# Turning the down products of a dense mixture of experts, with the token weights spread over the partitions

## The diff under test

The first 15 of the 16 down products are turned: `w2` is the stationary operand and the 256 tokens of the half stream past it, in two tasks of two inner blocks each (`up` and `gelu` are cut in two as well). The answer then has the features on the partitions, so a token's weight must lie along the free dimension, the same on every partition. The weights are transposed to 8 rows, written to a buffer in device memory, and read back broadcast to 128 partitions by two transfers per half. VectorE multiplies each answer by its row and adds it to an accumulator. The accumulator is transposed back on TensorE (`acc_back`) and added to `x` (`acc_add`), once per half. The sixteenth down product keeps its old form. The split of the inputs moves from VectorE to GpSimd for all experts but the first of each half. The split of `w1` becomes eight tasks, its low part takes the place of `w1`, and the broadcast weights take the place of `kd`. The table of priorities is replaced as a whole.

```diff
+        add("w1_part", 0, "POOL", 1.9, ("w1_part", 0, e - 1) if e else ("d_norm", 1), e=e)
...
+        if u:
+            add("acc_back", 0, "PE", 0.5, ("product", 0, E1 - 1), frees=(("e_add", 1),))
+            add("acc_add", 0, "DVE", 0.45, ("acc_back", 0), ("b2_add", 0))
...
+        add("rows_in", u, "IO", 5.0, ("weightsT_copy", u))
...
+            maker = "DVE" if e == 0 else "POOL"
...
-            add("up", u, "PE", 1.42, ("x_lo", u, e), earlier("up", 1), e=e, frees=(earlier("gelu", 1), ("prob", UNITS - 1)))
-            add("gelu", u, "ACT", 1.6, ("up", u, e), earlier("down", 2), ("table", 0), e=e)
-            add("down", u, "PE", 1.8, ("gelu", u, e), e=e, frees=(earlier("answers", 2), ("e_xT", HALVES - 1) if i == LAST else None))
-            add("answers", u, "DVE", 0.65, ("down", u, e), ("weights", u), earlier("answers", 1) if e else ("b2_add", u), e=e)
...
+            if i == LAST:
+                add("acc_back", u, "PE", 0.5, ("product", u, e - 1), frees=(("e_add", 1), ("acc_add", 0)))
+                add("acc_add", u, "DVE", 0.45, ("acc_back", u), ("b2_add", u))
+                add("down", u, "PE", 1.87, ("gelu_b", u, e), e=e, frees=(earlier("product", 2), ("e_xT", HALVES - 1)))
+                add("answers", u, "DVE", 0.65, ("down", u, e), ("acc_add", u), e=e)
+                continue
+            add("down_a", u, "PE", 0.86, ("gelu_a", u, e), earlier("down_b", 1), e=e,
+                frees=(earlier("product", 2),))
+            add("down_b", u, "PE", 0.86, ("gelu_b", u, e), ("down_a", u, e), e=e)
+            add("product", u, "DVE", 0.84 if e else 0.42, ("down_b", u, e), ("product", u, e - 1) if e else ("rows_in", u), e=e)
...
+    weight_rows = chip.kd[:].rearrange("p b j k -> p (b j k)").rearrange("p (u e n) -> p u e n", u=HALVES, e=E1)
+    acc, product = xT, qT[:, 0, :]
...
+    ROWS = (slice(0, 2), slice(2, E1))
+    token_weights = nc.dram_tensor("token_weights", (HALVES, E1, HALF), F32, kind="Internal").ap()
...
+        for u in both:
+            sp.wait_ge(combT_sb[u].sem, combT_sb[u].at(1))
+            sp.dma_start(token_weights[u], combT[:, u, :]).then_inc(written[u].sem, 16)
+            sp.wait_ge(written[u].sem, written[u].at(16))
+            for part, experts in enumerate(ROWS):
+                sp.dma_start(weight_rows[:, u, experts, :],
+                             token_weights[u:u + 1, experts, :].broadcast_to([P, len(range(E1)[experts]), HALF])
+                             ).then_inc(rows_in[u][part].sem, 16)
...
-                nc.tensor.transpose(bank_r[:, 0:P], comb_w[:, u, :], chip.ident[:]).then_inc(combT_ps[u].sem, 1)
+                for t in range(TPH):
+                    last = nc.tensor.transpose(bank_r[0:E1, t * P:(t + 1) * P], comb_w[:, u, t, :], chip.ident[:])
+                last.then_inc(combT_ps[u].sem, 1)
...
+            elif what in ("down_a", "down_b"):
+                e, i = rest[0], u * E1 + rest[0]
+                part = "ab".index(what[-1])
+                if part == 0:
+                    if i >= 2:
+                        pe.wait_ge(y_used.sem, y_used.at(i - 1))
+                pe.wait_ge(h_ready.sem, h_ready.at(i * M + 2 * part + 2))
+                for m in (2 * part, 2 * part + 1):
+                    last = nc.tensor.matmul(bank_y[i % 2][:, 0:HALF], chip.w2[:, e * M + m, :], h[:, i % 2, m, :],
+                                            start=(m == 0), stop=(m == M - 1), skip_group_check=True)
+                last.then_inc((y_ps if part else h_half_used).sem, 1)
+            elif what == "acc_back":
+                pe.wait_ge(e_added[1].sem, e_added[1].at(1))
+                if u:
+                    pe.wait_ge(x_done.sem, x_done.at(1))
+                pe.wait_ge(acc_ready.sem, acc_ready.at(u + 1))
+                for t in range(TPH):
+                    last = nc.tensor.transpose(bank_b[:, t * P:(t + 1) * P], acc[:, u, t * P:(t + 1) * P], chip.ident[:])
+                last.then_inc(acc_ps.sem, 1)
...
+            elif what in ("x_hi", "x_lo") and rest[0]:
...
+                    nc.gpsimd.tensor_copy(fT_hi[:, i % 2, :], fT_e[:, i % 2, :]).then_inc(x_high.sem, 1)
...
+                    nc.gpsimd.tensor_tensor(fT_lo[:, i % 2, :], fT_e[:, i % 2, :], fT_hi[:, i % 2, :].bitcast(F32),
+                                            ALU.subtract).then_inc(x_split.sem, 1)
...
+            elif what == "product":
+                e, i = rest[0], u * E1 + rest[0]
+                for part, experts in enumerate(ROWS):
+                    if e == experts.start:
+                        dve.wait_ge(rows_in[u][part].sem, rows_in[u][part].at(16))
+                dve.wait_ge(y_ps.sem, y_ps.at(i + 1))
+                nc.vector.tensor_tensor(product if e else acc[:, u, :], bank_y[i % 2][:, 0:HALF], weight_rows[:, u, e, :],
+                                        ALU.mult).then_inc(y_used.sem, 1)
+                dve.wait_ge(y_used.sem, y_used.at(i + 1))
+                if e:
+                    last = nc.vector.tensor_tensor(acc[:, u, :], acc[:, u, :], product, ALU.add)
...
```

More of the change, by code:

```diff
@@ L84, in signal @@
         def signal(name):
-            return Signal(*free.pop())
+            return Signal(*free.pop()) if free else Signal(self.nc.alloc_semaphore("back_" + name), 0)
         return signal
@@ L115, in done, with one_home @@
         self.eng.wait_ge(self.sem, self.k)
+def one_home(nc, ctx, earlier, later):
+    with nc.sbuf_tensor(*earlier) as first:
+        pass
+    return first, ctx.enter_context(nc.sbuf_tensor(*later))
 class Chip:
@@ L165, in __init__ @@
         self.rb = sb("rb", [P, E1])
-        self.b2 = sb("b2", [P, TPH, D])
+        self.b2 = sb("b2", [P, D])
         sem = lambda name: ctx.enter_context(nc.semaphore(name))
@@ L1058 @@
 LAST = HALVES * E1 - 1
-EXPERTS = "x_e", "x_hi", "x_lo", "up", "gelu", "down", "answers"
+EXPERTS = ("x_e", "x_hi", "x_lo", "up_a", "up_b", "gelu_a", "gelu_b", "down_a",
+           "down_b", "down", "product", "answers", "w1_part")
 copied_on = lambda k: "ACT" if k % 4 == 3 else "DVE"
@@ L1090, in back_order @@
         add("q_copy", u, "ACT", 0.45, ("q", u))
+    for e in range(E1):
+        add("w1_part", 0, "POOL", 1.9, ("w1_part", 0, e - 1) if e else ("d_norm", 1), e=e)
     for k in range(UNITS):
@@ L1147, in back_order @@
         add("weights", u, "DVE", 0.2, ("weight_tanh", u))
-        add("weightsT", u, "PE", 0.12, ("weights", u), ("best", u))
+        add("weightsT", u, "PE", 0.24, ("weights", u), ("best", u))
         add("weightsT_copy", u, "ACT", 0.3, ("weightsT", u))
+        add("rows_in", u, "IO", 5.0, ("weightsT_copy", u))
         add("b2", u, "PE", 0.43, ("weightsT_copy", u))
@@ L1262, in stage_back @@
                               "combT_sb", "b2_ps", "b2_added"))
-    x_scaled, x_high, x_split, w1_high, w1_split = (sem(n) for n in ("x_scaled", "x_high", "x_split", "w1_high", "w1_split"))
+    x_scaled, x_high, x_split, w1_split = (sem(n) for n in ("x_scaled", "x_high", "x_split", "w1_split"))
+    h_half_used = sem("h_used")
     h_ps, h_ready, y_ps, y_used, x_done = (sem(n) for n in ("h_ps", "h_s", "y_ps", "y_used", "x_done"))
+    x_first, acc_ready, acc_ps = (sem(n) for n in ("x_first", "acc_ready", "acc_ps"))
     dve_steps, pool_steps = sem("dve"), sem("pool")
@@ L1267, in stage_back, with answer_bank, wait_split @@
     taps = lambda c, k: chip.weight("conv_w")[:, c * TAPS + k:c * TAPS + k + 1]
-    def answer_bank(i, t):
-        bank = bank_last if i == HALVES * E1 - 1 and t else bank_y[i % 2]
-        return bank[:, t * D:(t + 1) * D]
+    def answer_bank(t):
+        return (bank_last if t else bank_y[LAST % 2])[:, 0:D]
+    ROWS = (slice(0, 2), slice(2, E1))
+    written = [Signal(chip.x_in[u], 16) for u in both]
+    rows_in = [[Signal(sem, 16) for sem in (chip.ctxT_in[u], chip.w_in[u])] for u in both]
+    token_weights = nc.dram_tensor("token_weights", (HALVES, E1, HALF), F32, kind="Internal").ap()
+    def wait_split(eng, i):
+        if i % E1:
+            eng.wait_ge(x_split.sem, x_split.at(i - i // E1))
+        else:
+            eng.wait_ge(x_first.sem, x_first.at(2 * (i // E1) + 2))
     @block.sync
@@ L1448, in _ @@
                 pe.wait_ge(comb_ready[u].sem, comb_ready[u].at(1))
-                nc.tensor.transpose(bank_r[:, 0:P], comb_w[:, u, :], chip.ident[:]).then_inc(combT_ps[u].sem, 1)
+                for t in range(TPH):
+                    last = nc.tensor.transpose(bank_r[0:E1, t * P:(t + 1) * P], comb_w[:, u, t, :], chip.ident[:])
+                last.then_inc(combT_ps[u].sem, 1)
             elif what == "b2":
                 pe.wait_ge(combT_sb[u].sem, combT_sb[u].at(1))
-                nc.tensor.matmul(bank_r[:, HALF:2 * HALF], combT[:, u, :], chip.b2[:].rearrange("p t d -> p (t d)"),
-                                 start=True, stop=True).then_inc(b2_ps[u].sem, 1)
-            elif what == "up":
-                e, i = rest[0], u * E1 + rest[0]
[L1456 to L1464, removed]
@@ new lines, in _ @@
```

(128 more changed lines are left out.)

25 lines of the change are left out of this document (14 added, 11 removed), and 33 rows, old and new, of the table PRIORITY.

## The program it belongs to

```python
normed = _layernorm(hidden_states, rn_g, rn_b)
logits = (jnp.einsum('bld,ed->ble', normed, router_w) + router_b).astype(jnp.float32)
top_w, top_idx = jax.lax.top_k(logits, K)
top_w = jax.nn.softmax(top_w, axis=-1)
onehot = jax.nn.one_hot(top_idx, E, dtype=top_w.dtype)
combine = jnp.einsum('blke,blk->ble', onehot, top_w)
out = jnp.zeros_like(hidden_states)
for e in range(E):
    h = _layernorm(hidden_states, ln_g[e], ln_b[e])
    h = jax.nn.gelu(jnp.einsum('bld,di->bli', h, w1[e]) + b1[e], approximate=False)
    h = jnp.einsum('bli,id->bld', h, w2[e]) + b2[e]
    out = out + combine[..., e:e + 1] * h
```

## Where the time went without the edit

| what | value |
| --- | --- |
| median of 3 runs | 215.79 us (215.21 to 231.8) |
| the profiled execution's own time | 214.57 us |
| span of the slowest core in it | 212.8 us (cores 210.5 to 212.8) |
| TensorE busy | 193.0 us, 91% |
| VectorE, ScalarE, GpSimd busy | 133.0, 119.6, 34.4 us |
| granted TensorE clock | 0.999 to 1.000 on every core |

### Profiler output for the unedited kernel

The page is one execution under the profiler, slowest core; times in us unless marked ns, Lnnn a source line. Parts: engine busy times, 40 slices in busy tenths (PEclk is TensorE's granted clock), DMA queues, the critical chain, the costliest instruction groups (busy, mean ns, idle before and its releaser), DMA issues.

```text
span 212.8 us, 4130 instructions; the slowest of 8 cores (210.5 to 212.8 us)
## 1 busy us (share of the span) xinstructions
PE 193.0 (91%) x1511; PEld 141.5 (67%) x1518; DVE 133.0 (62%) x400; ACT 119.6 (56%) x316; POOL 34.4 (16%) x72
## 2 busy tenths in 40 slices
PE   6888789898899999998999988896799999999995
PEld 6544434344344699995334455574599999999995
DVE  1438898988875557536477667758987454744322
ACT  2251595968834333224397689832786546776550
POOL 7203100000020100001899103005110001000000
PEclk9999999999999999999999999999999999999999
DMA  6999999940000000000000000000000000010000
GB/s 139 256 323 349 342 334 337 351 180 0 3 0 2 0 3 0 3 0 0 2 3 2 3 0 3 5 0 0 0 3 0 0 5 0 2 28 0 0 3 25
DMA packets 2922, 14.39 MB, mean 68 GB/s; under 512 B 324, under 2 KB 1622, under 8 KB 2134
## 3 DMA queue, kind: packets, MB, share of 16 engines
q1 hardware_dynamic: 2486, 13.87, 20.2%
q10 hardware_dynamic: 416, 0.26, 0.5%
HBM read 13.86 MB, written 0.26 MB: 66 GB/s over the span
## 4 chain that ended last, share of the span: by engine, by line
PE 66%; DVE 16%; ACT 10%; issue 4%; DMA 2%; POOL 1%; DVEq 0%; ACTq 0%
PE d_bk L1485 13%; PE d_bk L1345 4%; PE d_bk L1467 4%; PE d_bk L1469 4%; PE d_bk L1468 4%; PE b_x L649 4%; PE b_w L527 3%; PE b_c L662 3%; PE d_bk L1335 3%; PE b_y L662 3%; PE d_bk L1413 3%; DVE b_xc L927 2%; DMA c_x<-x 2%; PE b_y L591 2%; PE d_bk L1357 1%
## 5 line engine op out<-in xcount | busy, mean ns | idle before, releaser
L1573 ACT ACTIVATE d_h<-d_bk,c_w 128x256 f32<-128x256 f32 x64 | 25.1, 475 | 17.7 <-PE d_bk L1469 17.7
L1485 PE MATMUL d_bk<-c_w,d_h 128*128 128x128 f32 x256 | 31.1, 275 | 0.0
L1485 PEld LDWEIGHTS d_bk<-c_w,d_h 128*128 128x128 f32 x256 | 30.0, 192 | 0.1
L527 PE MATMUL b_w<-b_warm 128*128 128x512 bf16 x113 | 29.1, 379 | 0.2
L1740 DVE SCALAR_TENSOR_TENSOR c_x<-d_bk,d_comb,c_x 128x128 f32<-128x128 f32 x32 | 9.8, 346 | 15.7 <-PE d_bk L1485 15.6
L1467 PE MATMUL d_bk<-d_fT_hi,c_w_hi 128*128 128x256 f32 x64 | 19.5, 305 | 0.0
L1507 ACT ACTIVATE d_prob<-d_bk,d_negtop 128x128 f32<-128x128 f32 x64 | 17.9, 384 | 2.0 <-PE d_bk L1345 1.6
L527 PEld LDWEIGHTS b_w<-b_warm 128*128 128x128 bf16 x117 | 11.4, 99 | 10.4 <-issue 0.3
L1468 PE MATMUL d_bk<-d_fT_lo,c_w_hi 128*128 128x256 f32 x64 | 17.9, 279 | 0.0
L1469 PE MATMUL d_bk<-d_fT_hi,c_w_lo 128*128 128x256 f32 x64 | 17.9, 279 | 0.0
L1650 DVE TENSOR_REDUCE d_negtop<-d_bk 128x4 f32<-128x512 f32 x16 | 10.6, 686 | 7.9 <-PE d_bk L1335 7.9
(11 more groups left out here) (279 smaller groups left out, 394.3 us busy)
## 6 DMA issues: line engine op xcount, KB each, us to landing
c_w<-ffn_w SPq DMA_DIRECT2D x2, 2048.0 KB, 20.0
c_gate<-ffn_gate SPq DMA_DIRECT2D x1, 2048.0 KB, 28.3
c_up<-ffn_up SPq DMA_DIRECT2D x1, 2048.0 KB, 33.5
c_down<-ffn_down SPq DMA_DIRECT2D x1, 2048.0 KB, 38.5
c_w<-pack SPq DMA_DIRECT2D x1, 1224.0 KB, 12.4
c_w<-pack SPq DMA_DIRECT2D x1, 594.0 KB, 9.5
c_ctx_t<-ctxT SPq DMA_DIRECT2D x2, 256.0 KB, 5.0
c_ctx_n<-ctx SPq DMA_DIRECT2D x1, 512.0 KB, 7.2
```

Source lines behind the costliest of these rows:

```text
L527: nc.tensor.matmul(bank_f, warm[:, 0:P], warm[:], start=True, stop=True)
L1485: last = nc.tensor.matmul(answer_bank(i, t), h[:, i % 2, m, t * P:(t + 1) * P], chip.w2[:, e * M + m, :], start=(m == 0), stop=(m == M - 1))
L1573: nc.scalar.activation(h[:, i % 2, m, :], pair(bank_h[m // 2])[:, m % 2, :], ACT.Gelu, bias=chip.weight("b1")[:, e * M + m:e * M + m + 1]) ...
```

## On the chip

About level: a run takes 0.49% more time than it did.

The changed kernel takes 216.0 us (median of 20 runs; the kernel before, beside it, 215.12 us). The ratio to the kernel before is 1.0049, with a 95% interval of 1.0028 to 1.007: slower by half a per cent, about 1.1 us. The forecast was 216.2 us, reckoned from the 215.79 us of the first three runs before. The ratio is taken from undisturbed runs alone: in the others the cores of one die or of both showed a lower granted clock and the time was 231 us or more, and the two medians still count them.

A forecast was written before the change was run, and what follows sets the result against it. TensorE was taken to bound the kernel where the change acts. Terms: -0.75 + 0.44 + 0.2 + 1.4 = +1.3 us, against which 1 us may come back by the new order; forecast 216.2 us, range 213.0 to 219.5 us.

The forecast's parts named there:

- That TensorE bounds the stage: Expert stage: TensorE sets the time, busy all 50 us from 155 to 205 us, so dense products count by TensorE time.
- the relief of VectorE: Expert stage: VectorE loses the splits, 0.29 and 0.42 us an expert, but was not the limit there, so no gain counted.
- The halved weight loads: Turned down products: half the weight loads go, but they were hidden behind the products.
- The gain of the turned product: Down products on TensorE: 1.73 us instead of 1.78 us, 0.05 us an expert, 0.75 us over fifteen.
- The tail: End of the kernel: turning back half 1's sum and adding it, ahead of or behind the last down product, costs about 1.4 us.
- The transposes: Added on TensorE: two transposes back, 0.44 us, and two more small transposes for the weights, 0.2 us.
- That 1 us would come back by the new order: Start of the experts, at 154.3 us after a 1.4 us wait for normalised rows: new order may return 1 us.
- The trip through device memory: Weights' write and broadcast read, from 157.6 us: if 13 us, they hold TensorE 4 to 5 us, to 221 us.

## Afterwards

### Why the prediction was right, and which of its steps were wrong

The forecast was 216.2 us, no change; the changed kernel takes 216.0 us, 1.0049 times the kernel before (1.0028 to 1.007).

**The main cause.** The expert stage is TensorE's from end to end (before the change TensorE is not idle in it on any core), and turning the down product hardly shortens its work there: the same columns pass in f32, in 8 instructions of 256 columns instead of 16 of 128. With the turned product alone put into the kernel before, the kernel took 213.86 us, 0.9944 of before (0.9917 to 0.9971), and the stage from the first up product to the last answer 55.3 us where it was 56.2 us: 0.9 us won, 0.06 us for each of fifteen products. Everything that the turned form needs costs more than that in the same stage: without any wait for the weights the stage takes 57.1 us, 1.8 us more than with the turned product alone. In the profiled execution a stall, in which TensorE waits for VectorE and VectorE for the token weights on their way through device memory, brings it to 57.4 us on two cores and to 57.8 or 57.9 us on four. Won 0.9 us, spent 1.8 to 2.6 us: in the stage 0.9 to 1.7 us are lost, and the timed ratio shows 1.1 us.

**That TensorE bounds the stage** held. It is busy 50 of 50 us there, before and with the turned product alone, and the relief of VectorE, whose input splits went to GpSimd, brought nothing: with the splits put back on it, the cores without a stall took the same 57.0 to 57.1 us. The halved weight loads brought little: a load takes 0.19 us, and the loads overlap the products. The Trainium skill, page "TensorE: Matmul & The Clock Gate", section "Wait — 56ns, not 53.3ns?", gives a matmul a fixed cost of about 2.5 ns over its columns at the full clock; the traces agree in kind at a granted clock of 1.000, with 0.111 us for an instruction of 128 columns and 0.216 us for one of 256, a little less than two of 128. By that page's figure eight instructions fewer are an estimated 20 ns; the measurement decides, and it is 60 ns for each expert, of which 50 ns lie in the product itself (1.78 us against 1.73 us).

**The gain of the turned product** was set at 0.75 us. It is 0.9 us: right in kind, sized a fifth too low.

**The tail** is the step that failed. The prediction had the turning back of the second half's sum on the path, for 1.4 us. With that turning back left out, the time from the last up product to the last answer stayed the same, and 0.35 to 0.4 us of waiting for the last gelu took its place. What lengthened the tail was the order: the last half of the up product now runs behind the fifteenth down product, so its gelu has too little work to hide behind. With the old order there, and the turning back of the second half left out, the stage fell by 0.43 us. So the order and that turning back cost 0.43 us together, by another way than the one forecast. The old order with the turning back kept was not run.

**The transposes** were set at 0.44 us for turning back and 0.2 us for the weights. The 1.4 us of the tail held another 0.44 us. Read as one half each, both pairs were priced at twice what a pair takes in the full stream: for the first half the two transposes of the sum take 0.22 us, and those of the second half are hidden. The weights' own transposes grew from 0.11 to 0.22 us per half, 0.22 us for both, as forecast.

**The bias product was missing.** It adds the experts' output biases, weighted. It now has 8 partitions and four instructions and holds TensorE 0.64 us, where one over 128 partitions in two took 0.43 us: 0.41 us for both halves. And the group of products right behind it is slower: counted from the end of one group to the end of the next, the half up product behind the first takes 0.90 us instead of 0.71 us, and the last down product behind the second 1.98 us instead of 1.78 us (read with the old order in the tail, where no wait for a gelu mixes in). That is 0.4 us more. The cut of `up`, `gelu` and `down` into halves costs next to nothing: two half up products take 1.41 us, as the whole one did before, and two half down products 1.73 us, as uncut. All groups of the stage not named here are together 0.1 us longer than with the turned product alone. With these, 0.43 + 0.22 + 0.22 + 0.41 + 0.4 + 0.1 = 1.8 us: the whole difference of a core without a stall is named. With the trip, both turnings back and the first bias product out and the old order in the tail, the stage took 56.04 us. The sum of these rows gives 56.0 us, with 0.43 us for a new wait for a gelu that the left-out product uncovered. So the bias product and the first turning back are read from the rows and borne out together, not each shown by a run of its own.

**That 1 us would come back by the new order** failed. The wait for the normalised rows ahead of the experts is 1.5 us after the change and was 1.4 us before, and the first up product starts no sooner.

The forecast came out 0.2 us from the median, and part of that is luck. It was reckoned as a rise of 0.4 us from 215.79 us, the median of three runs; beside the changed kernel, the kernel before took 215.12 us, and the measured rise was 1.1 us. Within the sum, misses offset each other: the tail was priced 1.0 us and the turning back of the halves 0.2 us too high and the gain 0.15 us too low, while 0.4 us for the bias products, 0.4 us for what follows them, the stall, and the 0.9 us or so that was to come back were missing or did not come.

**The trip through device memory** was named as the way to a slower end, with 13 us for the trip and 221 us for the kernel. It takes 0.36 us for the copy, 1.3 or 1.4 us for the write, and 4.0 to 5.0 us from the issue of the first broadcast to the first product on VectorE, by core: 6.8 us at most, about half of that. The margin was still too small: TensorE waits 0.4 to 0.6 us on four of eight cores. With the weights loaded early, the stage took 57.0 or 57.1 us on all cores, so the trip is the cause of the stall. What took up the margin is mainly the order of TensorE. The prediction let the trip begin when the weights exist, at 157.6 us. On the slowest core they exist at 157.24 us, but TensorE transposes them only from 161.59 us on and the copy starts at 162.29 us. A trip of 6.6 us from 157.24 us would have ended 5 us before the first product did start, at 168.93 us, and the whole stall of that core is 0.7 us. That an earlier place for these transposes would end it is an estimate from these rows; no run moved them. The split on GpSimd has a small part: with the splits back on VectorE the copy started 0.28 us earlier, since ScalarE was no longer held ahead of it. The Trainium skill, page "GPSIMD Engine Reference", section "3.1 Elementwise — side-by-side cycle accounting", has a two-input elementwise operation about twice as slow there as on VectorE; the trace agrees, 0.74 us against 0.42 us for 128x256 f32.

### What to carry to other kernels

Where TensorE is full, count a new form of a product by the columns that pass, from rows of the same shape, and then count every small matmul that the form brings along: here each turned product won 0.06 us, and each bias product lost 0.2 us itself and 0.2 us in what followed it. Read a tail by its waits, not by the length of what was added: a thing added ahead of the last product is free while that product waits for something else, and the order of the last few tasks can cost more than the addition. Count a slow transfer from the place that its first link has in the order of a full engine, not from the moment its data exist: here 4.35 us lay between the two. A link on an engine working for others (the copy of the weights on ScalarE, behind a split on GpSimd) took another 0.3 us of the margin.

### What the hardware showed that was not expected

A product over 8 partitions was not cheaper here than one over 128, and it slowed the group behind it. The four instructions of 128 columns took 0.64 us, although four such instructions with all partitions take 0.44 us. A down product of 16 instructions took 2.05 us right behind it, with no wait shown, where it takes 1.78 us in the stream of the kernel before. The weight loads (PEld) show where the time goes. This is the first bias product of the changed kernel, on a core without a stall (start, us):

```profile
163.53 0.28 PE L1526 MATMUL d_bk<-d_fT_hi,c_w_lo 128*128 128x256 f32 x1
163.74 0.52 PEld L1506 LDWEIGHTS d_bk<-c_b,d_combT 8*128 8x128 f32 x4
163.74 0.71 PE L1506 MATMUL d_bk<-c_b,d_combT 8*128 8x128 f32 x4
164.38 0.19 PEld L1524 LDWEIGHTS d_bk<-d_fT_hi,c_w_hi 128*128 128x128 f32 x1
164.38 0.39 PE L1524 MATMUL d_bk<-d_fT_hi,c_w_hi 128*128 128x256 f32 x1
```

And this is the bias product over 128 partitions of the kernel before:

```profile
159.86 0.28 PE L1469 MATMUL d_bk<-d_fT_hi,c_w_lo 128*128 128x256 f32 x1
159.86 0.30 PEld L1452 LDWEIGHTS d_bk<-c_b,d_combT 128*128 128x128 f32 x2
159.97 0.59 PE L1452 MATMUL d_bk<-c_b,d_combT 128*128 128x256 f32 x2
160.19 0.52 PEld L1485 LDWEIGHTS d_bk<-c_w,d_h 128*128 128x128 f32 x3
160.40 0.38 PE L1485 MATMUL d_bk<-c_w,d_h 128*128 128x128 f32 x2
```

Before, the first weights of the bias product and of the group behind it are loaded while the product ahead still runs, 0.11 and 0.21 us ahead of their own product. After, neither load runs ahead: each starts 0.2 us after the last product ahead of it has started, together with its own product, and so stands bare. That the number of partitions is the reason is not shown: no run changed it alone.

In the profiled execution of the changed kernel the first broadcast load falls into three groups by core. From its issue to the first product on VectorE pass 3.97 us on cores 3 and 6, 4.45 us on cores 1 and 5, and 4.9 to 5.0 us on cores 0, 2, 4 and 7. Those are exactly the groups of the stage, 57.1, 57.4 and 57.8 us: one microsecond in one load sets 0.7 us of the stage's length. The groups belong to the execution and not to the cores. In the kernel without the second half's turning back, whose program is the same up to the tail, that stretch took 3.4 to 4.7 us, longest on core 3, and there the stage was long on cores 3, 5 and 7. Why the load differs is open.
